# Attention block on one core: order of the remainder of the probabilities, and how mask, maximum and softmax scale are computed

## What was changed

In each step DVE now does: mask addition of the tile two ahead, reciprocal of the tile one ahead, maximum of the tile two ahead, `half_lo` of the present tile, then the evictions. Before: mask and maximum, reciprocal, evictions, `half_lo`. The mask is added by a plain `tensor_tensor`, and one negated reduction over the whole row writes `neg_max`. The scale 1/sqrt(128) goes into b_Q once and into each pair's W_Q, on POOL; ahead of the first pair ACT's copy of W_Q waits for it. The exponential has no scale.

```diff
 # start, GpSimd
+                pool.wait_ge(w_in[0], 16)
+                pool.tensor_scalar(raw[:, part(0)], raw[:, part(0)], SCALE, 1.0, ALU.mult, ALU.mult).then_inc(wq_scaled, 1)
                 for kind in range(3):
                     hi, lo = (w[:, kind, :, :].rearrange("p c n -> p (c n)") for w in w_qkv)
 # start, ScalarE
                     act.wait_ge(w_in[kind], 16)
+                    if kind == 0:
+                        act.wait_ge(wq_scaled, 1)
 # start, VectorE
                 dve.wait_ge(bias_in, 16)
+                v.tensor_scalar(biases[:, 0, :], biases[:, 0, :], SCALE, None, ALU.mult)
 # attention, GpSimd
                             split_weights(raw_qkv[:, 2, :], w_of(2), wsplit_to(i, 1))
+                            pool.tensor_scalar(raw_qkv[:, 0, :], raw_qkv[:, 0, :], SCALE, 1.0, ALU.mult, ALU.mult).then_inc(S["wq_scaled_in"], 1)
                         if (u, q) == (3, 0) and not last:
+                            wait(pool, S["wq_scaled_in"], i + 1)
 # attention, ScalarE
                     nc.scalar.activation(probs[s][:, 0:w], s_tiles[q % 2][:, 0:w], ACT.Exp, bias=neg_max[:, s:s + 1],
-                                         scale=SCALE, accum_out=row_sum[:, s:s + 1]).then_inc(S["exp_done"], 1)
+                                         accum_out=row_sum[:, s:s + 1]).then_inc(S["exp_done"], 1)
 # attention, VectorE
+                def mask_diagonal(i, u, q):
+                    wait_apart(dve, dve_spare, (S["scores"], tiles_to(i, u, q)))
+                    diag = s_tiles[q % 2][:, q * P:(q + 1) * P]
+                    v.tensor_tensor(diag, diag, mask[:, :], ALU.add).then_inc(S["masked"], 1)
+
                 def maximum(i, u, q):
                     s = q % SLOTS
-                    t = s_tiles[q % 2]
-                    n = tiles_to(i, u, q)
-                    wait_apart(dve, dve_spare, (S["scores"], n))
-                    diag = t[:, q * P:(q + 1) * P]
-                    v.tensor_tensor_reduce(out=diag, in0=diag, in1=mask[:, :], scale=1.0, scalar=-3e38, op0=ALU.add,
-                                           op1=ALU.max, accum_out=m_diag[:, s:s + 1]).then_inc(S["partial_max"], 1)
-                    if q:
-                        v.tensor_reduce(out=m_rest[:, s:s + 1], in_=t[:, 0:q * P], axis=AX.X,
-                                        op=ALU.max).then_inc(S["partial_max"], 1)
-                    wait(dve, S["partial_max"], (2 * QT - 1) * UNITS * i + (2 * QT - 1) * u + 2 * q + 1)
-                    other = m_rest if q else m_diag
-                    v.tensor_scalar(neg_max[:, s:s + 1], m_diag[:, s:s + 1], other[:, s:s + 1], -SCALE,
-                                    ALU.max, ALU.mult).then_inc(S["max_ready"], 1)
+                    wait(dve, S["masked"], tiles_to(i, u, q))
+                    v.tensor_reduce(out=neg_max[:, s:s + 1], in_=s_tiles[q % 2][:, 0:(q + 1) * P], axis=AX.X,
+                                    op=ALU.max, negate=True).then_inc(S["max_ready"], 1)
...
                 def pair(i, first, last):
                     for u, q, pieces, ahead, more in schedule(first, last):
                         if ahead:
-                            maximum(*after(i, u, q, AHEAD))
+                            mask_diagonal(*after(i, u, q, AHEAD))
                         if more:
                             invert(*after(i, u, q, 1))
+                        if ahead:
+                            maximum(*after(i, u, q, AHEAD))
                         if first and (u, q) == (1, 0):
                             dve.wait_ge(S["h1_lo"], NORM1_BANKS - EARLY)
+                        half_lo(i, u, q)
                         for n, what, k in pieces:
                             if what in TAKE and (what != "wo" or last and u == UNITS - 1):
                                 TAKE[what](bank_of(n, k), *target(i, u, what, k), k)
                         if not last and (u, q) == NORMS_AT:
                             bound(i)
-                        half_lo(i, u, q)
```

More of the change, by code:

```diff
@@ L297, in prepare @@
         ones_ready, wv_squared, bound_in, norm_psum = (sem(n) for n in ("ones_ready", "wv_squared", "bound_in", "first_norm_psum"))
+        wq_scaled = sem("wq_scaled")
         chain = sem("prep_chain")
@@ L504, in attend @@
         mask = sbl("mask", [P, P])
-        m_diag, m_rest, neg_max, row_sum, inv_sum, inv_scaled = (
-            sbl(n, [P, SLOTS]) for n in ("m_diag", "m_rest", "neg_max", "row_sum", "inv_sum", "inv_scaled"))
+        neg_max, row_sum, inv_sum, inv_scaled = (
+            sbl(n, [P, SLOTS]) for n in ("neg_max", "row_sum", "inv_sum", "inv_scaled"))
         x_first, xn_first = g["x_first"], g["xn_first"]
@@ L516, in attend @@
                  "gates_ready", "weighed", "res_ready", "var2_ready", "guess2", "xn2_ready", "h2_T", "h2_full", "h2_lo", "squared",
-                 "raw_qkv_in", "raw_o_in", "mask_zero", "mask_ready", "w_hi", "w_split",
-                 "scores", "partial_max", "max_ready", "exp_done", "inv_ready", "inv_scaled",
+                 "raw_qkv_in", "raw_o_in", "mask_zero", "mask_ready", "w_hi", "w_split", "wq_scaled_in",
+                 "scores", "masked", "max_ready", "exp_done", "inv_ready", "inv_scaled",
                  "half_hi", "half_lo", "wv_squares", "norm_psum", "v_bound", "bound_chain", "z_psum", "z_hi", "z_lo",
@@ L1254, in _ @@
                 for q in range(AHEAD):
+                    mask_diagonal(0, 0, q)
                     maximum(0, 0, q)
```

## The program it belongs to

```python
h = _layernorm(x) * (1 + ca) + sa
q = einsum('bpd,hde->bphe', h, W_Q) + b_Q      # k, v alike
scores = einsum('bqhe,bkhe->bhqk', q, k) / sqrt(128)
scores = where(causal, scores, -100000.0)
attn = softmax(scores, axis=-1)
z = einsum('bkhe,bhqk->bqhe', v, attn)
out = einsum('bqhe,hed->bqd', z, W_O) + b_O
x = x + ga * out
...                                            # second layernorm, router, experts
```

## The kernel as it stood

| | |
|---|---|
| median of 3 runs | 1035.24 us (1029.88 to 1036.47) |
| profiled execution: time, span | 1034.97 us, 1033.2 us |
| mean granted clock of PE | 0.974 |
| PE busy | 936.6 us (91%) |
| DVE busy | 809.6 us (78%) |
| POOL busy | 658.8 us (64%) |
| ACT busy | 481.6 us (47%) |

### Its profile

The page is one execution under the profiler, slowest core; times in us unless marked ns, Lnnn a source line. Parts: engine busy times, 40 slices in busy tenths (PEclk is TensorE's granted clock), DMA queues, the critical chain, the costliest instruction groups (busy, mean ns, idle before and its releaser), DMA issues. The chain is left out here.

```text
span 1033.2 us, 20161 instructions
## 1 busy us (share of the span) xinstructions
PE 936.6 (91%) x5441; PEld 739.0 (72%) x5441; DVE 809.6 (78%) x2114; ACT 481.6 (47%) x953; POOL 658.8 (64%) x851
## 2 busy tenths in 40 slices
PE   5889898989999999999999999999999995888997
PEld 5677676767777677777777777777777674667886
DVE  7588786887788778877887788778879978677666
ACT  2465454544554455445554454445544443233432
POOL 2468675766676767676767676767676776244534
PEclk9899999999999999999999999999999997798999
DMA  5255455555544454445544554455445572420001
GB/s 174 58 89 96 89 132 89 95 91 97 127 93 90 91 129 96 89 87 128 101 84 87 128 101 85 89 128 99 87 86 102 133 134 55 77 72 1 22 21 41
DMA packets 322102, 94.80 MB, mean 92 GB/s; under 512 B 312433, under 2 KB 318705, under 8 KB 321905
## 3 DMA queue, kind: packets, MB, share of 16 engines
q1 hardware_dynamic: 322032, 94.08, 44.1%
HBM read 16.42 MB, written 2.10 MB: 18 GB/s over the span
## 5 line engine op out<-in xcount | busy, mean ns | idle before, releaser
L685 POOL TENSOR_SCALAR halves<-probs,inv_sum 128x128 f16<-128x128 f32 (+7 forms) x256 | 222.8, 870 | 256.2 <-issue 171.4
L1137 DVE SCALAR_TENSOR_TENSOR halves<-probs,inv_scaled,halves 128x128 f16<-128x128 f32 (+7 forms) x256 | 264.5, 1033 | 45.3 <-POOL inv_scaled L687 45.0
L987 ACT ACTIVATE probs<-s_tile,neg_max 128x128 f32<-128x128 f32 (+7 forms) x256 | 188.9, 738 | 200.1 <-DVE neg_max L1098 199.3
L1094 DVE TENSOR_REDUCE m_rest<-s_tile 128x1 f32<-128x128 f32 (+6 forms) x224 | 153.1, 684 | 0.0
L814 PE MATMUL s_tile<-k_hi,q_hi 128*128 128x512 f32 (+3 forms) x384 | 139.5, 363 | 13.7 <-ACT probs L987 13.2
L814 PE MATMUL z_bank<-pT,v_hi 128*128 128x512 f16 (+3 forms) x384 | 127.2, 331 | 23.1 <-DMA pT<-halves 22.0
L815 PE MATMUL s_tile<-k_lo,q_hi 128*128 128x512 f32 (+3 forms) x384 | 134.2, 349 | 0.0
L816 PE MATMUL s_tile<-k_hi,q_lo 128*128 128x512 f32 (+3 forms) x384 | 133.5, 348 | 0.0
L815 PE MATMUL z_bank<-pT,v_hi 128*128 128x512 f16 (+3 forms) x384 | 126.7, 330 | 0.0
L816 PE MATMUL z_bank<-pT,v_lo 128*128 128x512 f16 (+3 forms) x384 | 123.3, 330 | 0.0
L814 PE MATMUL p_bank<-h_hi,w_qkv_hi 128*128 128x512 f32 x256 | 104.2, 407 | 15.0 <-POOL w_qkv_lo L718 10.0
(11 more groups left out here) (228 smaller groups left out, 2264.2 us busy)
## 6 DMA issues: line engine op xcount, KB each, us to landing
pT<-halves SPq DMA_TRANSPOSE x512, 2.6
raw<-in_wqkv SPq DMA_DIRECT2D x7, 768.0 KB, 4.9
raw<-in_wo SPq DMA_DIRECT2D x8, 256.0 KB, 2.9
out<-acc SPq DMA_DIRECT2D x3, 512.0 KB, 3.0
acc<-in_x SPq DMA_DIRECT2D x2, 512.0 KB, 4.9
wm<-in_wmod SPq DMA_DIRECT2D x1, 1024.0 KB, 9.0
acc<-in_x SPq DMA_DIRECT2D x1, 1024.0 KB, 11.2
raw<-in_wa SPq DMA_DIRECT2D x1, 1024.0 KB, 5.3
```

The lines of the kernel that those rows point to most:

```text
L685: pool.tensor_scalar(halves[s][:, 0, 0:q + 1, :], probs[s][:, 0:(q + 1) * P].rearrange("p (k n) -> p k n", n=P), inv_sum[:, s:s + 1], P_SC ...
L987: nc.scalar.activation(probs[s][:, 0:w], s_tiles[q % 2][:, 0:w], ACT.Exp, bias=neg_max[:, s:s + 1], scale=SCALE, accum_out=row_sum[:, s:s ...
L1094: v.tensor_reduce(out=m_rest[:, s:s + 1], in_=t[:, 0:q * P], axis=AX.X, op=ALU.max).then_inc(S["partial_max"], 1)
L1137: v.scalar_tensor_tensor(out=halves[s][:, 1, 0:q + 1, :], in0=probs[s][:, 0:(q + 1) * P].rearrange("p (k n) -> p k n", n=P), scalar=inv_sc ...
```

## Measured

The edit saved 1.6% of the run time.

| | before | changed |
|---|---|---|
| median | 1033.5 us (1029.88 to 1036.47, 4 runs) | 1017.02 us (1016.0 to 1018.41, 4 runs) |
| ratio, 95% interval | | 0.9843 [0.9805, 0.988] |
| profiled execution: time, span | 1034.97 us, 1033.2 us | 1016.0 us, 1014.2 us |
| mean granted clock of PE | 0.974 | 0.984 |
| busy: PE, DVE, POOL, ACT | 936.6, 809.6, 658.8, 481.6 us | 926.4, 788.7, 662.6, 479.3 us |

A forecast was written before the change was run, and what follows sets the result against it. The prediction took PE, 92 to 95 us of each 100 us busy in attention, as the bound, so DVE savings count only where they end PE waits. Sum: 1035 - 17 + 4 = 1022 us, range 1003 to 1042.

The forecast's parts named there:

- The remainder fills the gap in which DVE waits for ACT's half of k (k_hi), and its transposes start sooner: Attention stage, DVE: remainder ahead of evictions uses k_hi waits (22.9 us in 39 evictions); one transpose about 2 us sooner.
- Half of 35.2 us of waits comes back, 17 us: Attention stage, PE: waits for transposed probabilities (22.0 us) and the exponential (13.2 us), ceiling 35.2 us; 17 us expected back.
- some 2 us more of PE waiting for late remainders of evictions: Attention stage: evictions now behind the probabilities' remainder finish later, so PE waits some 2 us more.
- The rival named beforehand: Evictions k_lo, q_lo, z_lo delayed: 0.3 us on each of 192, 58 us less 17, near 1076 us; slower by over 1%: 0.22.
- A saving of 0.22 us on each tile from the new maximum: DVE, each tile: accumulator read (0.138) and joining operation (0.214) removed, 128 more columns reduced (0.132); saves 0.22 us.
- the 56 us: DVE time saved by the new maximum on 256 tiles at 0.22 us each, mostly in DVE's idle time.
- The reciprocal comes about 1 us sooner: DVE, attention stage: reciprocal no longer waits behind the maximum, comes about 1 us sooner, and so does POOL's rounded half.
- 2 us at the start for W_Q's scaling: Kernel start: W_Q's scaling ahead of ScalarE's first copies costs about 2 us, estimated from 0.7 us per pass on two engines.

## Looking back

### Why the prediction was right, and where its terms were off

**The main cause.** The kernel went from 1033.5 to 1017.0 us above all because DVE now computes the remainder of the probabilities (what rounding them left, the second thing that PE needs transposed) ahead of the evictions of other units' results. With that line alone moved the kernel took 1022.6 us beside 1032.7 before; with it alone put back the changed kernel took 1030.8, a ratio of 0.9994 [0.9974, 1.0015]. PE's wait for transposed probabilities fell from 22.0 to 7.2 us and returned to 24.5 when the line was put back. The second part is the reciprocal ahead of the maximum: without it the changed kernel took 1023.9 us. Beside the old maximum, though, it brought nothing: the kernel before with both orders and the one with the remainder moved alone have the same ratio, 0.9903. The forecast was 1022 us, between 1003 and 1042, faster by over 1%, and it held.

**In part this was luck.** The prediction had 17 us of waits coming back and 2 us of new ones; the trace has 32.7 us coming back and 23.2 new. Both were far too small, and the two misses largely cancel in the sum.

**The remainder fills the gap in which DVE waits for ACT's half of k (k_hi), and its transposes start sooner: right in direction.** The prediction had the remainder start about 2 us sooner; the 896-column one starts 2.6 us sooner against k_lo, and the gap ahead of that k_lo shrank from 1.73 to 0.16 us. Over 500 us the gaps ahead of k_lo shrank only from 22.9 to 17.3 us.

**Half of 35.2 us of waits comes back, 17 us: somewhat low.** The 35.2 us were PE's waits for transposed probabilities and for the exponential that frees a score bank. 14.8 us of the first and 7.9 of the second came back, 22.7 us. A wait left out of the sum, PE for POOL's remainder of the weights (10.0 us, 1.4 or 1.5 in each of seven pairs), went too.

**"some 2 us more of PE waiting for late remainders of evictions": the term that was mis-sized.** These are DVE's halves of the evictions: z_lo of the attention's output, q_lo and k_lo of the projections. PE's waits for z_lo rose by 16.1 us (4.7 to 20.8), those for q_lo by 3.0 (7.5 to 10.5), those for k_lo by 4.1 (0.2 to 4.3): 23.2 us. The prediction looked at the evictions ahead of which DVE was idle (k_lo) and passed over z_lo, ahead of which it was not: in 500 us of the kernel before DVE had 22.9 us of idle time ahead of k_lo and 0.0 ahead of z_lo, and every remainder put ahead of it delays it by its whole length, 1.0 to 1.1 us. With the z evictions alone back in front the kernel took 1002.6 us, so their part of this term cost 14.4 us of time by the medians, 12.6 by the ratios. The rival named beforehand, 0.3 us of waiting behind each of 192 evictions and 1076 us in all, was thus real for z but too large in sum: 23 us in place of 58.

**A saving of 0.22 us on each tile from the new maximum: wrong.** It was summed from durations (0.138 + 0.214 - 0.132), and instructions on one engine overlap. The accumulator read ran beside the reduction, and the new reduction has to wait for the mask: start of mask to end of maximum is 1.27 us before and 1.28 after at 768 columns. DVE's busy time fell by 20.9 us and not 56, and 6.4 of these are another operation's, which went from 1.29 to 0.23 us in six pairs. The Trainium skill, in "VectorE: DVE Perf Modes", section "Two Vector instructions with no wait between them", says that an operation which also writes its accumulator is two instructions, the main one and a read; the trace agrees, it shows 0.29 us and then 0.14. With the maximum and the scale alone changed the kernel took 1039.7 us, slower by 0.8%. The traces suggest POOL's scaling of W_Q in each pair (0.62 us), ahead of a rounded half that DVE was already waiting for, for 0.7 us a pair of that; no run took it away alone, and the prediction had the scaling only at the start. The error on the maximum was harmless only because the sum did not lean on the 56 us.

**The reciprocal comes about 1 us sooner: right, but not free.** In a tile of 896 columns it started 1.32 us after the mask operation and now starts 0.20 after it. But where it stands between mask and maximum it waits in some tiles for ACT's row sum (12.7 us in 500 us, none before), and the maximum waits behind it, so in tiles of 512 columns mask to maximum takes 1.40 us in place of 1.01.

**2 us at the start for W_Q's scaling: right for the first projection, not for the end.** It began 1.7 us later (27.97 for 26.27 us), but the first mask operation came 0.12 us later (35.18 for 35.06). From 15 to 35 us PE had a granted clock of 0.91 before and 1.00 in the changed kernel; several projection matmuls of 128x512 took 0.63 us there before and 0.39 or 0.40 in the changed kernel.

**What stays open.** The changed kernel is 4.0 us faster than the one that has both orders and the old maximum (1017.0 and 1021.0 us), with intervals that just overlap (0.9843 [0.9805, 0.988] and 0.9903 [0.9869, 0.9938]) and equal pairs (103.1 and 103.2 us). Through which wait the earlier reciprocal gains its time was not shown: without it PE's wait for transposes is 7.5 us, with it 7.2. And 1.8 of the 19.0 us between the two profiled spans lie at the end, mostly in the experts, at a granted clock of 0.96 in place of 0.94.

### What to carry to other kernels

When an in-order engine's work is reordered, list for each item moved back whether the engine was idle ahead of it and who waits for it: PE's waits rose by 4.1 us for k_lo, which had a gap ahead of it in DVE, and by 16.1 us for z_lo, which had none and was worth 14.4 us of time when it was put back in front. Price a chain on one engine by the starts in the timeline and not by the sum of durations. An item that has a long chain behind it (a reciprocal, then POOL, then DVE, then a DMA) can go where its engine waits for itself, but check that its own input is there by then, or all that stands behind it waits too.

### What the runs showed of the hardware

POOL's rounded half is slower where it starts together with DVE's remainder. The full-width one, kernel before and changed, 220 to 720 us:

```profile
L685 POOL TENSOR_SCALAR halves<-probs,inv_sum 128x1024 f16<-128x1024 f32 x20 | 22.4, 1118 | 13.5 <-issue 13.5
```

```profile
L691 POOL TENSOR_SCALAR halves<-probs,inv_sum 128x1024 f16<-128x1024 f32 x19 | 39.2, 2064 | 32.2 <-issue 32.2
```

The same operation takes 1.12 us and then 2.06. In the changed kernel it starts at 550.81 us, where DVE starts the 896-column remainder at 550.83 for 1.14 us, and 0.94 us is what POOL loses. With the z evictions back in front it starts beside z_lo and takes 1.12 us again, but the 896-column remainder, which then starts inside it, takes 1.38 us in place of 1.14. The 768-column half went the other way, from 1.40 to 0.90 us: before, it started 0.24 us into the 640-column remainder (0.87 us); in the changed kernel that remainder starts 0.12 us into the half and takes 1.45. So in these pairs the one that starts inside the other is lengthened; at 550.8 us, with starts 0.02 us apart, it was POOL's. The Trainium skill, "GPSIMD Engine Reference", section "1. Specifications", states contention with DVE instructions that have two SBUF inputs; the remainder is one (probabilities and rounded half), and these numbers agree. So a new order on DVE also shifts which instructions of POOL and of DVE are slowed; no run isolates what that is worth.

An instruction of DVE that waits for the one in front of it started 0.32 us after it, and an independent one 0.20 to 0.21 us after it, at 128 columns out of PSUM; an independent instruction of 0.15 us put between them cost 0.00 to 0.02 us where its own input was ready.
